# The first layer's sum of messages with its parts taken in another order and one step further apart

**Trace summary.** One profiled execution on the slowest core, in us unless ns is written; L12 is line 12 of the kernel. 1 busy time (PEld: TensorE's weight loads), 2 busy tenths in 40 slices (PEclk: granted clock), 3 DMA queues, 4 the chain that ended last, 5 costly groups with the idle time before them and its releaser, 6 DMA issues. The chain is left out here.

```text
span 2216.3 us, 29180 instructions
## 1 busy us (share of the span) xinstructions
PE 1332.0 (60%) x5777; PEld 904.3 (41%) x5777; DVE 1346.6 (61%) x2743; ACT 939.8 (42%) x2027; POOL 1305.9 (59%) x1279
## 2 busy tenths in 40 slices
PE   3999999999999617777730000177775444444442
PEld 2565566666656404455520000055453333333332
DVE  2799999989999675555520000389996544444443
ACT  1888888888888503333310000045553111111110
POOL 3677777777777204666657777100002777777776
PEclk8999999999999855555555555578876555555555
DMA  2455555565555521111101111022332222222221
GB/s 76 127 176 175 173 178 181 177 174 172 178 172 176 184 72 27 40 42 42 42 22 28 27 26 28 20 67 78 78 77 65 43 46 50 49 48 51 50 49 33
DMA packets 220028, 194.89 MB, mean 88 GB/s; under 512 B 134417, under 2 KB 145549, under 8 KB 219882
## 3 DMA queue, kind: packets, MB, share of 16 engines
q1 hardware_dynamic: 182362, 157.65, 23.7%
q0 software_dynamic: 37632, 36.89, 8.4%
HBM read 92.16 MB, written 111.09 MB: 92 GB/s over the span
## 5 line engine op out<-in xcount | busy, mean ns | idle before, releaser
L1586 POOL DMA_INDIRECT gx_a<-x_table,isrc_a x196 | 188.5, 962 | 357.8 <-DMA isrc_a<-srcx 298.4
L1141 POOL DMA_INDIRECT y_table<-xw,lasti x196 | 202.0, 1031 | 184.4 <-ACT xw L1172 131.7
L1228 PE MATMUL bank<-wts,msg_a 128*64 128x128 f32 x588 | 144.4, 397 | 269.2 <-DVE msg_a L1713 249.5
L627 POOL DMA_INDIRECT xe<-xs,isrc x196 | 205.2, 1047 | 122.9 <-issue 48.0
L1240 DVE TENSOR_TENSOR_SCAN run_a<-keep_a,run_a,bank 64x512 f32<-64x512 f32 x144 | 182.9, 1270 | 122.2 <-PE bank L1228 96.7
L627 POOL DMA_INDIRECT xe<-xt,idst x196 | 200.3, 1022 | 65.5 <-issue 65.5
L1596 POOL DMA_INDIRECT out<-orow_a,ilast_a x196 | 201.4, 1027 | 60.6 <-issue 56.5
L1318 POOL DMA_INDIRECT xw<-y_table,srci x196 | 185.5, 947 | 72.1 <-issue 62.4
L661 PE MATMUL bank<-a,wts 128*128 128x512 f32 x392 | 209.4, 616 | 22.5 <-ACT b L749 18.8
L1228 PEld LDWEIGHTS bank<-wts,msg_a 128*64 128x64 f32 x588 | 84.8, 159 | 322.5 <-issue 279.2
L829 DVE SCALAR_TENSOR_TENSOR b<-bank,col,b 128x512 f32<-128x512 f32 x196 | 145.9, 744 | 37.3 <-ACT b L755 36.1
(11 more groups left out here) (205 smaller groups left out, 3379.0 us busy)
## 6 DMA issues: line engine op xcount, KB each, us to landing
y_table<-yrow SPq DMA_DIRECT2D x98, 268.0 KB, 2.5
xT<-x SPq DMA_DIRECT2D x49, 512.0 KB
out<-orow SPq DMA_DIRECT2D x98, 256.0 KB
x_table<-x1row SPq DMA_DIRECT2D x98, 256.0 KB, 5.4
keep_a<-same_d SPq DMA_DIRECT2D x147, 128.0 KB
xd_d<-xe SPq DMA_DIRECT2D x98, 64.0 KB
ea_s<-ea SPq DMA_DIRECT2D x1, 6272.0 KB, 21.6
xd_a<-xd_d SPq DMA_DIRECT2D x49, 128.0 KB, 2.1
```

Of the source, the lines that this page charges most:

```text
L627: pool.indirect_dma_start(xe[s.odd][:, t, n * ROW:(n + 1) * ROW], None, rows, bass.IndirectOffsetOnAxis(ap=i[s.odd][:, t:t + 1], axis=0)). ...
L1141: pool.indirect_dma_start(v.y_table, bass.IndirectOffsetOnAxis(ap=v.lasti[:, t:t + 1], axis=0), v.xw[:, t, ROW2:2 * ROW2], None, bounds_ch ...
L1228: z = nc.tensor.transpose(bank[s.odd][0:C, t * P:(t + 1) * P], msg[s.odd][:, t, :], v.ident)
L1586: pool.indirect_dma_start(gx[s.odd][:, t, :], None, v.x1_table, bass.IndirectOffsetOnAxis(ap=isrc[s.odd][:, t:t + 1], axis=0)).then_inc(s_ ...
```

**Old kernel.**

- time, median of 3: 2219.12 us (2217.04 to 2219.14)
- profiled execution, time and span: 2217.94 us, 2216.3 us
- PE, DVE, ACT, POOL busy over the span: 60%, 61%, 42%, 59%
- in 900 to 1000 us (inside the stage): PE 76.99 us, DVE 55.38, ACT 36.68, POOL 68.44; granted clock 0.55
- scatters of the stage, L1141: 196, first and last start 846.4 and 1140.7 us

**Task.**

```
msg = xw[s] * att[:, :, None]
out = jax.ops.segment_sum(msg, d, num_segments=n) + b1
x = jax.nn.elu(_layer_norm(out, ln1_g, ln1_b))
z = x @ W2
```

**Modification.** In TensorE's body the variance moves to two steps back, the features to three, and the centring to one step back and to the end of the body. In ScalarE's body the inverse root (now two steps back) and the copy of the features come first, then the squares and the exponential. In VectorE's body `elu_rows` moves to the front and to three steps back, the scan to one step back, `norm_apply` to two steps back, and `elu_line` to the end. VectorE's loop drains one step more. The operations themselves, their tiles and their buffers stay as they are.

```diff
@@ -1156,10 +1156,10 @@
                         t.then_inc(s_xp, 1)
 
                 def body(s):
-                    variance(nc, pe, s.back(1), bank, w, a, s_sq, s_ln, s_var)
+                    variance(nc, pe, s.back(2), bank, w, a, s_sq, s_ln, s_var)
                     message_turn(nc, pe, s, bank, msg, v, s_msg, s_run, s_fp)
-                    centre_halves(nc, pe, s, bank, w, run, s_run, s_u, s_h)
-                    features(s.back(2))
+                    features(s.back(3))
+                    centre_halves(nc, pe, s.back(1), bank, w, run, s_run, s_u, s_h)
                 run_steps(pe, body, 3)
 
             @block.scalar
@@ -1174,10 +1174,10 @@
                             bank[5 + s.odd][:, 0:264].rearrange("p (c h n) -> p c h n", c=2, h=2), ACT.Copy).then_inc(s_xc, 1)
 
                 def body(s):
+                    norm_scale(nc, act, s.back(2), bank, b, vec(EPS), s_g, s_e, s_var, s_ln, s_rs)
+                    features(s.back(3))
                     squares(nc, act, s.back(1), bank, a, v.b1c, s_h, s_y, s_sq)
                     elu_exp(nc, act, s.back(2), a, b, vec(G1), vec(BE1), s_u, s_e)
-                    features(s.back(3))
-                    norm_scale(nc, act, s.back(1), bank, b, vec(EPS), s_g, s_e, s_var, s_ln, s_rs)
                 run_steps(act, body, 3)
 
             @block.vector
@@ -1193,13 +1193,13 @@
                                 ).to_broadcast([P, 8, HEADS, C // HEADS]), ALU.mult).then_inc(s_both, 1)
 
                 def body(s):
+                    elu_rows(nc, dve, s.back(3), a, g, yT, s_e, s_g, s_y, s_xp)
                     messages(s)
                     message_sum(nc, dve, s, both, msg, s_both, s_fp, s_msg)
+                    segment_scan(nc, dve, s.back(1), bank, keep, run, s_keep, s_fp, s_h, s_run)
+                    norm_apply(nc, dve, s.back(2), bank, b, v.b1c, s_rs, s_u)
                     elu_line(nc, dve, s.back(2), b, g, vec(G1), v.be1p, s_u, s_y, s_g)
-                    elu_rows(nc, dve, s.back(2), a, g, yT, s_e, s_g, s_y, s_xp)
-                    segment_scan(nc, dve, s, bank, keep, run, s_keep, s_fp, s_h, s_run)
-                    norm_apply(nc, dve, s.back(1), bank, b, v.b1c, s_rs, s_u)
-                run_steps(dve, body, 2)
+                run_steps(dve, body, 3)
 
 
 def centre_halves(nc, pe, s, bank, w, run, s_run, s_u, s_h):
```

**Forecast.** TensorE's step was taken to be bound by a new loop through ScalarE and VectorE: 2.58 + 4.11 = 6.69 us plus about 0.1, against 6.38, so 15 to 20 us more over 49 steps. Forecast 2236 us, range 2222 to 2250.

**Effect.** The edit cost 0.94% of the run time.

The changed kernel takes 2238.99 us (median of 4, 2237.78 to 2239.35) against 2218.55 us for the kernel before in the same comparison (2217.04 to 2219.14). The ratio is 1.0094 with a 95% interval of 1.0082 to 1.0107, or about 20 us more.

A forecast was written before the change was run, and what follows sets the result against it.

The forecast's parts named there:

- The loop, one step long: Centring, squares, exponential, `elu_rows`, messages, message sum, transpose, features, then centring again: forecast to set the step at 6.69 us plus hand-offs.
- The step: TensorE's time from centring to centring: forecast 6.69 us and about 0.1 more for hand-offs, against 6.38 before.
- Squares to transpose: ScalarE and VectorE from end of centring to transpose: 0.99 to `elu_rows`, then 0.43, 0.71 and 0.45, together 2.58 us.
- Transpose, features and centring: TensorE's work after the message sum, forecast as 4.96 - 0.85 = 4.11 us of the step.
- The wait that was to go: TensorE's idle 1.42 us per step for the scan after its own transpose, which the change was forecast to remove.
- The way in which it could have come out faster: VectorE's chain hidden, only squares between centring and variance: 4.96 + about 0.9 = 5.9 us a step, 2196 us; faster 0.10.
- the loop's share: The longer step over the stage's 49 steps: 0.3 to 0.4 us x 49 = 15 to 20 us more.
- steps at the full clock: Where the clock is granted in full, only TensorE's part shrinks, so such steps were forecast to lose somewhat more; no size given.

**Why the prediction was right.**

The forecast of 2236 us, within 2222 to 2250, held at 2238.99, with the direction and the mechanism as it gave them. The main cause is the loop through VectorE and ScalarE, which made TensorE's step 6.67 us instead of 6.38 at the same clock: 14.4 of the 20.09 us that the stage grew. Two terms that it hardly counted, the clock (+12.4) and the ends of the loops (-6.8), cancelled in part, and that was luck.

- **The loop, one step long, is shown by an experiment.** On TensorE the centring became the last work of a step, and the transpose of the next messages waits for a message sum that VectorE forms only after `elu_rows`, which waits for ScalarE's exponential, which stands behind the squares of that very centring. With `elu_rows` alone moved behind the message sum, and everything else as changed, the step fell from 6.67 to 5.52 us at the same clock of 0.50, and the kernel took 2171.84 us, 1.9% less than the kernel before in the same comparison.
- **The step was right: 6.69 us and about 0.1 for hand-offs forecast, 6.67 measured.** Squares to transpose was put at 2.58 us and took 2.72 (1001.49 to 1004.21), with 0.13 us between the exponential's end and `elu_rows` and 0.15 between the sum's end and the transpose. Transpose, features and centring were put at 4.11 us and took 3.92 (1004.21 to 1008.13). In the order before, the transpose came last in TensorE's work and was counted to its end, 1.06 us; now the features start 0.82 us behind it. The two errors, 0.14 and -0.19 us, nearly cancel.
- **The wait that was to go did go.** TensorE's 1.42 us for the scan are gone, since the scan ends at 1005.24 and the centring starts at 1006.05. They came back as 0.64 us for the squares and 0.90 for the message sum, 1.54 us together, and the rest of the 0.3 us by which the step grew is TensorE's work, now cut in two pieces, lasting 0.17 us longer (6.67 - 1.54 = 5.13 against 4.96).
- **The way in which it could have come out faster is the one that the loop forbids.** It supposed that only the squares stood between centring and variance, 5.9 us a step and 2196 us. That state was seen once `elu_rows` stood behind the sum, with a step of 5.52 us, as the gap was 0.56 us and not about 0.9; the 2171.84 us also hold what the clock gave, 0.97 over 900 to 1000 us. The squares' gap is not the main cost: with the variance moved behind the transpose, so that TensorE never waited for the squares, the kernel took 2244.60 us, a ratio of 1.0132 to the kernel before against 1.0094 for the changed kernel: more and not less.
- **The size came partly from terms that were mis-sized.** 0.3 to 0.4 us x 49 = 15 to 20 us was forecast as the loop's share, and 0.30 x 48 = 14.4 was found. For steps at the full clock the forecast said that they would lose "somewhat more". In the profiled execution there were none left: the granted clock fell from 0.55 to 0.50 over 900 to 1000 us, and the short steps that disappeared had been worth up to 12.4 us before. The ends of the stage gave 6.8 us back (4.6 + 0.4 + 1.8): the first two scans follow each other after 2.17 us instead of 6.09, and the last two after 5.46 instead of 6.13. That the total came out at the 20 us forecast from the loop alone is in part luck.

The Trainium skill says, under "Part 1: The HAM clock gate" of "TensorE: Matmul & The Clock Gate", that TensorE's clock is set by how busy it has recently been. The traces fit it, as an extra matmul put into TensorE's wait for the message sum went with a granted clock of 0.54 over 840 to 1140 us instead of 0.50, in one trace of each; and they warn against reading the clock off an average over many steps: TensorE was busy 76.99 us of 100 before and 76.85 after, with clocks of 0.55 and 0.50.

What stays open is why the clock rose once in four or five steps before and in none after. TensorE's idle time per step was one piece of 1.42 us before and two of 0.64 and 0.90 us after. With the variance moved behind the transpose it was one piece of 2.8 us, and the clock was 0.75 over 900 to 1000 us; with `elu_rows` moved behind the sum it was one piece of 0.56 us ahead of the rise to 0.97. No run here isolates what the clock followed in these four.

**What to carry to other kernels.**

When a part is put one step later to hide a wait, follow each engine's new order once around the step and ask whether a result of this step's last work is needed, through engines that take their instructions in order, before the next step's first work can start. An operation that waits belongs behind the ones that are ready: `elu_rows` behind the message sum, instead of ahead of it, was worth about 64 us here by the two ratios to the kernel before (1.0094 and 0.9806), the rise of the clock that went with it included. Compare steps at one granted clock first, and count the share of steps at the other clock as a term of its own.

**What the runs showed of the hardware that was not expected.**

A shorter step also brought a higher clock. With `elu_rows` moved behind the message sum, and TensorE's wait for that sum gone, TensorE worked from 836 to 842 us with one gap of 0.56 us a step, 5.44 us busy of 6; the granted clock then rose, to 0.97 over 900 to 1000 us, and the step went from 5.52 to 3.92 us. At that pace GpSimd, which scatters the rows, bound the stage, as the last rows of its timeline in that run show:

```profile
1096.73 0.97 POOL L1141 DMA_INDIRECT y_table<-xw,lasti  x1 [0.30 <-issue]
1098.01 0.97 POOL L1141 DMA_INDIRECT y_table<-xw,lasti  x1 [0.30 <-issue]
1108.61 0.98 POOL L1318 DMA_INDIRECT xw<-y_table,srci  x1 [9.63 <-ACTq L1314]
```

A scatter starts every 1.28 us here, so the four of a step are 5.1 us, more than the 3.92 us of a step. From the first, at 840.1, to the last, at 1098.0, the 196 scatters take 258 us, 1.32 us each. So only part of what TensorE gained reached the end of the stage: the 49 scans span 193.96 us instead of the changed kernel's 315.84, 121.9 us less, but the last scatter starts only 61.9 us earlier (1098.01 against 1159.87).
